# One-hot batches four ahead, and the mixer's product summed in the routing stage's PSUM

**Trace summary.** One profiled execution on the slowest core, in us unless ns is written; L12 is line 12 of the kernel. 1 busy time (PEld: TensorE's weight loads), 2 busy tenths in 40 slices (PEclk: granted clock), 3 DMA queues, 4 the chain that ended last, 5 costly groups with the idle time before them and its releaser, 6 DMA issues. The chain is left out here.

```text
span 4429.5 us, 70691 instructions
## 1 busy us (share of the span) xinstructions
PE 3750.2 (85%) x22183; PEld 3439.4 (78%) x22184; DVE 2180.4 (49%) x5278; ACT 786.3 (18%) x1404; POOL 1992.2 (45%) x1904
## 2 busy tenths in 40 slices
PE   0589989999998898868999999999868739999891
PEld 0489888888988888637999999999634639999891
DVE  5755455455545545354333333333242755565665
ACT  0210011011001101160111101111130523333331
POOL 2155555554565555206666666666200541111234
PEclk9888988998899999888999999999955559999995
DMA  4433333333333333335545444454312442111136
GB/s 123 135 125 105 116 119 113 109 121 116 106 118 118 111 108 122 128 134 181 184 158 187 158 167 167 160 187 154 111 49 88 142 138 76 59 59 59 54 95 186
DMA packets 247169, 547.79 MB, mean 124 GB/s; under 512 B 47007, under 2 KB 146451, under 8 KB 243515
## 3 DMA queue, kind: packets, MB, share of 16 engines
q0 software_dynamic: 92416, 254.60, 19.6%
q1 hardware_dynamic: 150309, 287.46, 17.9%
q10 hardware_dynamic: 4346, 4.80, 0.4%
HBM read 384.71 MB, written 161.96 MB: 123 GB/s over the span
## 5 line engine op out<-in xcount | busy, mean ns | idle before, releaser
L627 POOL DMA_INDIRECT sb_build_rows<-h,sb_build_idx x800 | 881.9, 1102 | 754.9 <-DVE sb_build_idx L810 552.3
L627 POOL DMA_INDIRECT sb_reload_rows<-h,sb_reload_idx x800 | 771.2, 964 | 506.0 <-DVE sb_reload_idx L810 285.0
L706 PE MATMUL ps_build_made<-sb_build_key_hot,sb_build_low_hot 128*128 128x98 f32 x3200 | 508.5, 329 | 125.8 <-DVE sb_build_key_hot L843 125.6
L706 PEld LDWEIGHTS ps_build_made<-sb_build_key_hot,sb_build_low_hot 128*128 128x128 f32 x3200 | 483.8, 241 | 143.3 <-DVE sb_build_key_hot L843 143.2
L720 PE MATMUL ps_reload_out<-sb_h,sb_reload_adj 128*128 128x256 f32 x2450 | 590.2, 393 | 0.0
L720 PEld LDWEIGHTS ps_reload_out<-sb_h,sb_reload_adj 128*128 128x128 f32 x2450 | 558.6, 304 | 19.0 <-issue 11.7
L720 PE MATMUL ps_build_out<-sb_h,sb_build_adj 128*128 128x256 f32 x2450 | 573.1, 390 | 0.0
L720 PEld LDWEIGHTS ps_build_out<-sb_h,sb_build_adj 128*128 128x128 f32 x2450 | 548.8, 305 | 0.0
L696 PE MATMUL ps_build_part<-sb_build_sel,sb_build_rows 128*128 128x64 f32 x3200 | 434.6, 295 | 40.7 <-DMA sb_build_rows<-h,sb_build_idx 29.1
L696 PEld LDWEIGHTS ps_build_part<-sb_build_sel,sb_build_rows 128*128 128x128 f32 x3200 | 428.2, 213 | 51.7 <-issue 48.2
L696 PEld LDWEIGHTS ps_reload_part<-sb_reload_sel,sb_reload_rows 128*128 128x128 f32 x3200 | 386.4, 193 | 13.0 <-issue 9.4
(11 more groups left out here) (316 smaller groups left out, 5234.5 us busy)
## 6 DMA issues: line engine op xcount, KB each, us to landing
adj<-sb_build_adj SPq DMA_DIRECT2D x200, 392.0 KB
sb_reload_adj<-adj SPq DMA_DIRECT2D x25, 3136.0 KB, 12.0
sb_raw<-W POOLq DMA_DIRECT2D x14, 1024.0 KB, 6.9
sb_ex_x<-routed SPq DMA_DIRECT2D x54, 256.0 KB
expert_out<-sb_ex_y SPq DMA_DIRECT2D x52, 256.0 KB, 2.2
sb_build_rows<-h,sb_build_idx POOLq DMA_INDIRECT x800, 2.8
sb_reload_rows<-h,sb_reload_idx POOLq DMA_INDIRECT x800, 2.8
h<-sb_h SPq DMA_DIRECT2D x98, 128.0 KB, 1.7
```

The source lines that it names most:

```text
L627: pool.indirect_dma_start(rows[:, s, c, :], None, d.h[:, :], bass.IndirectOffsetOnAxis(ap=idx[:, s, c:c + 1], axis=0)).then_inc(gathered[s ...
L706: last = nc.tensor.matmul(k.made[:, i % 2, q // (PB // 2), at:at + KEYS], k.low_hot[:, i % 2, q, :], k.key_hot[:, i % 2, q, :], start=True ...
```

**Old kernel.**

| what | value |
|---|---|
| median of three runs | 4411.08 us (4406.98 to 4416.02) |
| the profiled execution: its own time, its span | 4431.11 us, 4429.5 us |
| busy over the span | PE 85%, PEld 78%, DVE 49%, ACT 18%, POOL 45% |
| mean granted TensorE clock | 0.883 |
| PE before the products of one-hot batches (L706) | idle 125.8 us, of which 125.6 us ended by DVE |
| DMA | 547.79 MB, mean 124 GB/s |

**Computes.**

```python
def _hconv(x, src, dst, ew, w1, b1, w2, b2, g, b):
    h = jax.nn.relu(x @ w1 + b1)
    msg = ew[:, None] * h[src]
    agg = jax.ops.segment_sum(msg, dst, num_segments=x.shape[0])
    h = agg @ w2 + b2
    return jax.nn.relu(_bn(h, g, b))

# gnn(x): relu(bn(hconv2(relu(bn(hconv1(x))))) + x)
# mix(x): q, k, v = split(x @ w_qkv); k, v instance-normed per head
#         dots = k^T v over all nodes; out = (q @ dots / n) @ w_out + b_out
xn = _layernorm(x, axis=-1)
x = x + gnn(xn) + mix(xn)
# ffn: softmax of xt @ Wr + br, top 2 of 8 experts, each layernorm, W1, gelu, W2
x = x + ffn(_layernorm(x, axis=-1))
return x
```

**Change tried.** In the build convolution the buffers of one-hot batches grow from two to four. Four batches are made ahead of the loop, and each of a tile's 8 steps then makes one batch, four ahead of its use, where steps 0 to 2 made 2, 3 and 3 before. The fields that they are made from are kept as bf16 keys and fp32 weights. The load of the second convolution's first weights moves from the start stage to the first batch norm, into the space of these fields.

The second batch norm no longer computes `x_mixed`. The routing stage loads `x` and a block of `xT`; for each tile TensorE sums the product of `xT` with `w_mix` and the turned features, now an ordinary matmul by the identity, in one PSUM region; ScalarE adds `b_out` as it stages the features, in two instructions of 128 columns where there was one of 256.

```diff
-HOT_AT = {0: (0, 1), 1: (2, 3, 4), 2: (5, 6, 7)}
+AHEAD = 4
...
-                act.wait_ge(k.built, t * BATCHES + (i + 3))
+                act.wait_ge(k.built, t * BATCHES + (i + AHEAD + 1))
...
-                    last = nc.tensor.matmul(k.made[:, i % 2, q // (PB // 2), at:at + KEYS], k.low_hot[:, i % 2, q, :],
-                                            k.key_hot[:, i % 2, q, :], start=True, stop=True)
+                    last = nc.tensor.matmul(k.made[:, i % 2, q // (PB // 2), at:at + KEYS], k.low_hot[:, i % AHEAD, q, :],
+                                            k.key_hot[:, i % AHEAD, q, :], start=True, stop=True)
...
             def hot(t, i):
 
-                s = i % 2
+                s = i % AHEAD
...
-                dve.sem_inc(k.built, 2)
+                dve.sem_inc(k.built, AHEAD)
+                for i in range(AHEAD):
+                    hot(0, i)
                 with dve.Fori(0, T) as t:
                     for j in range(G):
                         select(t * G + (j + 1), (j + 1) % SLOTS)
-                        for i in HOT_AT.get(j, ()):
-                            hot(t, i)
+                        hot(t, AHEAD + j)
                         add(t * G + j, j)
                     add_dense(t)
...
-                pe.wait_ge(mix_out, CB)
-                pe.wait_ge(xT_loaded, 16)
-                for t in range(NT):
-                    if t >= 2:
-                        pe.wait_ge(mix_added, t - 1)
-                    nc.tensor.matmul(mixed_psum[:, t % 2, 0:C], m.ones[0:1, :], m.b_out[0:1, :], start=True, stop=False)
-                    for c in range(CB):
-                        last = nc.tensor.matmul(mixed_psum[:, t % 2, 0:C], xT[:, t, c, :], m.w_mix[:, c, :], start=False, stop=c == CB - 1)
-                    last.then_inc(mixed, 1)
...
-                for t in range(NT):
-                    n = TAIL if t == NT - 1 else P
-                    dve.wait_ge(mixed, t + 1)
-                    dve.wait_ge(x_loaded[t % slots], t // slots * 16 + 16)
-                    nc.vector.tensor_tensor(x[0:n, t % slots, :], mixed_psum[0:n, t % 2, 0:C], x[0:n, t % slots, :], ALU.add)\
-                        .then_inc(mix_added, 1)
...
             def turn(k, s):
+                sp.wait_ge(gnn_turned, k * BT + 2 * BT)
+                load_xT(k + 2, s)
                 store(k, s)
...
-            def turn_gnn(k):
+            def turn_gnn(k, s):
+                pe.wait_ge(xT_loaded[s], (k - s) * 8 + 16)
                 for j in range(BT):
                     pe.wait_ge(staged, k * BT + j + 1)
 
                     pe.wait_ge(joined, k * BT + bank_end(j))
                     out = acc[:, j // 2, j % 2, :]
                     for c in range(CB):
-                        last = nc.tensor.transpose(out[:, c * P:(c + 1) * P], gT_tile[:, j, c, :], m.ident[:, :])
+                        nc.tensor.matmul(out, xT[:, s, j, c, :], m.w_mix[:, c, :], start=c == 0, stop=False, skip_group_check=True)
+                    for c in range(CB):
+                        last = nc.tensor.matmul(out[:, c * P:(c + 1) * P], gT_tile[:, j, c, :], m.ident[:, :], start=False,
+                                                stop=c == CB - 1, skip_group_check=True)
                     last.then_inc(gnn_turned, 1)
...
-                    nc.scalar.activation(gT_tile[:, j, :, :], m.agg[:, :, at], ACT.Copy).then_inc(staged, 1)
+                    for b in range(CB):
+                        last = nc.scalar.activation(gT_tile[:, j, b, :], m.agg[:, b, at], ACT.Identity, bias=m.b_out[:, b:b + 1])
+                    last.then_inc(staged, 1)
...
-                        m.fields = bsb("fields", [P, 3, PAIRS])
+                        m.keys = bsb("keys", [P, 2, PAIRS + AHEAD * PB], BF16)
+                        m.pair_ew = bsb("pair_ew", [P, PAIRS + AHEAD * PB])
```

More of the change, by code:

```diff
@@ L43 @@
 assert FAST * GC <= NCH and SLOTS == 4 and G % SLOTS == 0 and NT % (G - 1) == 0
-HOT_AT = {0: (0, 1), 1: (2, 3, 4), 2: (5, 6, 7)}
+AHEAD = 4
+assert BATCHES == G and BATCHES % AHEAD == 0 and PAIRS + AHEAD * PB <= RUNS * P
 BUILD_AT = {1: (0, 1, 2), 2: (3, 4, 5), 3: (6, 7)}
@@ L314, in _ @@
             dve.wait_ge(fields_out, RUNS)
-            step(nc.vector.tensor_scalar(m.fields[:, 2, :], m.fields[:, 2, :], good[:, :], None, ALU.mult))
+            step(nc.vector.tensor_scalar(m.pair_ew[:, :], m.pair_ew[:, :], good[:, :], None, ALU.mult))
         @block.sync
@@ L374, in _ @@
                 act.wait_ge(fields_turned, k + 1)
-                n = min(P, PAIRS - k * P)
+                n = min(P, PAIRS + AHEAD * PB - k * P)
                 turned_fields = fields_psum[:, k % 2, 0:3 * P].rearrange("p (f e) -> p f e", f=3)
-                act.activation(m.fields[:, :, k * P:k * P + n], turned_fields[:, :, 0:n], ACT.Copy).then_inc(fields_out, 1)
+                act.activation(m.keys[:, :, k * P:k * P + n], turned_fields[:, 0:2, 0:n], ACT.Copy)
+                act.activation(m.pair_ew[:, k * P:k * P + n], turned_fields[:, 2, 0:n], ACT.Copy).then_inc(fields_out, 1)
         @block.gpsimd
@@ L834, in field @@
                 def field(f, width):
-                    return m.fields[:, f:f + 1, pairs].squeeze(1).unsqueeze(2).to_broadcast([P, PB, width])
+                    part = m.pair_ew[:, pairs] if f == 2 else m.keys[:, f:f + 1, pairs].squeeze(1)
+                    return part.unsqueeze(2).to_broadcast([P, PB, width])
                 def steps(width):
@@ L963, in build_parts @@
     k = Named()
-    k.low_hot = sb("low_hot", [P, 2, PB, P])
-    k.key_hot = sb("key_hot", [P, 2, PB, KEYS])
+    k.low_hot = sb("low_hot", [P, AHEAD, PB, P])
+    k.key_hot = sb("key_hot", [P, AHEAD, PB, KEYS])
     k.made = ps("made", [P, 2, 2, NODE_CHUNK])
@@ L1026, in batch_norm_stage @@
         if mixing:
-            slots = 4
             xT = sb("xT", [P, NT, CB, P])
             w_q, w_out = sb("w_q", [P, INNER // P, C]), sb("w_out", [P, INNER // P, C])
[L1030 to L1033, removed]
+            mix_loaded, xT_loaded = sem("mix_loaded"), sem("xT_loaded")
             mid_psum = ps("mid_psum", [P, 2, NODE_CHUNK])
@@ L1045, in _ @@
             def _(sp):
+                sp.dma_start(m.w1[:, :, :], d.cw1[1].rearrange("(c p) n -> p c n", p=P)).then_inc(blanked, 16)
+                sp.dma_start(m.b1c[:, :], d.cb1[1].to_broadcast([P, C])).then_inc(blanked, 16)
                 sp.wait_ge(cleared, 1)
@@ L1048, in _ @@
                     blank(sp, d, zeros, tile, blanked)
-                sp.wait_ge(blanked, 16 * (MAX_TILES // 2))
+                sp.wait_ge(blanked, 16 * (MAX_TILES // 2 + 2))
             @block.gpsimd
@@ L1207, in route_stage @@
         x = sb("x", [P, 2, BT, C])
+        xT = sb("xT", [P, 2, BT, CB, P])
         xn = sb("xn", [P, 2, BT, C])
@@ L1245, in route_stage @@
         x_loaded, sent = [sem("x_loaded0"), sem("x_loaded1")], [sem("sent0"), sem("sent1")]
+        xT_loaded = [sem("xT_loaded0"), sem("xT_loaded1")]
         block = ctx.enter_context(nc.Block())
@@ L1258, in load, with load_xT @@
             def load(k, s):
-                sp.dma_start(x[:, s, 0:BT - 1, :], d.x_mixed[bass.ds(k * (BT * P), (BT - 1) * P), :].rearrange("(t p) c -> p t c", p=P))\
+                sp.dma_start(x[:, s, 0:BT - 1, :], d.x[bass.ds(k * (BT * P), (BT - 1) * P), :].rearrange("(t p) c -> p t c", p=P))\
                     .then_inc(x_loaded[s], 16)
                 n = TAIL if isinstance(k, int) and k == NBLK - 1 else P
-                sp.dma_start(x[0:n, s, BT - 1, :], d.x_mixed[bass.ds(k * (BT * P) + (BT - 1) * P, n), :]).then_inc(x_loaded[s], 16)
+                sp.dma_start(x[0:n, s, BT - 1, :], d.x[bass.ds(k * (BT * P) + (BT - 1) * P, n), :]).then_inc(x_loaded[s], 16)
+            def load_xT(k, s):
+                sp.dma_start(xT[:, s, :, :, :].rearrange("p j c n -> p j (c n)"), d.xT[:, bass.ds(k * BT, BT), :]).then_inc(xT_loaded[s], 16)
             def store(k, s):
@@ L1278, in turn @@
                 load(k + 2, s)
+            load_xT(0, 0)
             load(0, 0)
+            load_xT(1, 1)
             load(1, 1)
@@ L1349, in route @@
                 if more:
-                    turn_gnn(k + 1)
+                    turn_gnn(k + 1, 1 - s)
                 turn(0)
@@ L1364, in route @@
                 nc.tensor.matmul(counts[:, BT * NX:2 * BT * NX], all_ones[:, :], both_picked, start=True, stop=True).then_inc(count_ready, 1)
-            turn_gnn(0)
+            turn_gnn(0, 0)
             tiles(pe, route, count=NBLK)
@@ L1850, in build @@
         m.b1 = sb("b1", [P, HB, NX])
-        m.b_out = sb("b_out", [1, C])
+        m.b_out = sb("b_out", [P, CB])
         loads = [(m.wr[:, :, :], d.Wr.rearrange("(c p) e -> p c e", p=P)), (m.br[:, :], d.br),
@@ L1870, in build @@
                     fsb, _, _ = make_tools(nc, first)
-                    m.w1, m.b1c = fsb("w1", [P, CB, C]), fsb("b1c", [P, C])
                     m.w2 = [fsb("w2_first", [P, CB, C]), w2_last]
```

(9 more changed lines are left out.)

**After the run.** The kernel now needs 5.4% less time.

The kernel after takes 4170.38 us (median of four runs, 4168.29 to 4173.17) against 4409.03 us for the kernel before on the same chips: a ratio of 0.9458, 95% interval 0.9442 to 0.9474, so 239 us less. The profiled execution of the kernel after took 4173.17 us. The profiled one of the kernel before took 4431.11 us, some 20 us above its median, so differences between the two traces sum to 258 us, not to 239.

The account below looks back on a forecast made before the run. The prediction took TensorE to bound the build stage, and neither engine to fill routing, whose chain is serial. From 4411 us it took 160 (build) and 85 (net, product's move), giving 4166 us, range 4100 to 4245.

Parts of the forecast that it names:

- The waits for one-hot batches: Build stage: nearly all TensorE idle before one-hot products, within 5.3 us per tile, goes; waits alone give about 105 us.
- the clock would rise with them: Build stage: granted clock rises from 0.88, since the reload stage, busy 99.5% of its time, is granted 1.00.
- a possible 185: Build stage: waits and clock together, 25 x 7.5 = 185 us; the forecast took 160 us.
- The end of the second batch norm: Second batch norm: the tail of 49 products goes, VectorE's 128.5 us waiting and 20.7 working, 149 us on the path.
- The price in routing: Routing stage: the moved product is charged 65 us over seven blocks, as the stage's chain is serial.
- the price of an instruction: Routing: 0.52 us each at half clock, so 2.6 us per tile, 18 us per block, or 9 at full clock.
- 6 us of each block hidden: Routing: about 6 us of a block's added TensorE work should hide behind the counting before it.
- The way to end slower that the prediction named: Build keeps 64.9 us per tile, half-clock routing costs 25 us or more a block: about 4437 us; slower 0.04.

**Why the prediction was right.**

The forecast was 4166 us and the kernel takes 4170.4. Its mechanisms hold, but the agreement to 4 us is partly luck: two terms were too cautious, one cost was not foreseen, and these nearly cancel; the gain of the first stage alone is known only to some 20 us.

**The waits for one-hot batches.** The prediction said that TensorE bounds the first convolution, that nearly all of its waits for VectorE's batches would go, and that the clock would rise with them; it took 160 us of a possible 185. The stage became 172 us shorter (1634 to 1462 us), and with this part of the change alone 173 us. This is the main cause of the measured gain: with this part alone the kernel took 4282.2 us, 131 us less, and with the other part alone, the move of the mixer's product, 4320.6 us, 92 us less. The idle before the products of batches fell from 125.8 to 8.1 us. TensorE's busy time for the products and the gathered parts fell from 943 to 865 us with the same instructions, as the granted clock went from 0.88 to 0.93; so the clock's share, 78 us, is nearly as large as that of the waits, 95 us after the new ones are taken off. The clock did not reach the 1.00 of the second convolution, and a wait for the next selection grew from 6 to 28 us, because the first batch that VectorE makes in a tile waits for TensorE's first product of it (142 us idle before these batches in all) and holds back the add and the selection behind it. Where the same four buffers were filled within the tile, these two were 6 and 0.9 us. What counts is when the batches are made, more than the number of buffers: with four buffers but each tile's batches made in its own first three steps, 87 us of waits and a clock of 0.89 came back, and 122 of the 172 us were lost. Whether the lead or the even spread over the steps does it was not separated.

**The end of the second batch norm.** The prediction read its price as VectorE's waits plus its work, 149 us on the path; 147.4 us went. With the bias left out of it, the old end still took 117 us, held by SyncE's queue, in which each load of `x` waits until the store ahead of it has landed, 2.4 us per tile. So a shorter product would have taken away some 32 us there, and no more. Moving the sum into the routing stage removes both the product's own time there and this queue of loads and stores.

**The price in routing.** The prediction charged 65 us and 40 us were paid; with the product left out the stage fell from 242 to 200 us, so this is all the product's. The step that was mis-sized is the price of an instruction: 0.52 us, read from a stretch at the half clock, with 6 us of each block hidden. In the kernel after the clock does not stay there. The timeline of the first block in routing:

```profile
3122.64 2.08 PE L1321 MATMUL ps_rt_acc<-sb_w_mix,sb_rt_xT 128*128 128x256 f32 x4 [46.94 <-DMA sb_rt_xT<-xT]
...
3127.63 1.03 PE L1321 MATMUL ps_rt_acc<-sb_w_mix,sb_rt_xT 128*128 128x256 f32 x4
3128.49 0.61 PE L1323 MATMUL ps_rt_acc<-sb_ident,sb_rt_gT_tile 128*128 128x128 f32 x4
```

The four product instructions of a tile take 2.08 us in the block's first tile, behind 46.94 us of idle time, and 1.03 us from the third tile on: the granted clock is 0.50 (1.2 GHz) from 3122.6 to 3127.3 us and 1.00 (2.4 GHz) from 3127.6 to 3134 us. The mean clock of the stage went from 0.53 to 0.68, so the logits behind the product got quicker as well (352 to 315 ns for an instruction). A block grew by 40 / 7 = 5.7 us where 65 / 7 = 9.3 us were charged. The 6 us of a block that were to hide behind the counting do not show: with the product TensorE is busy 41.6 us longer in the stage than without it (155.9 and 114.3 us), and the stage is 41.7 us longer. So the lower price of an instruction made up for work that was to be hidden and was not.

**What was not foreseen.** The second convolution, with unchanged code, became 24 us longer (1128 to 1153 us). The kernel with only the build part shows it (1157 us), the one with only the mixer part does not (1126 us), and with four buffers but no batches ahead it is gone again (1125 us). Ten added instructions of VectorE ahead of its loop, with nothing else changed, made it 1145 us and the kernel 17 us longer (ratio 1.0046, 1.0027 to 1.0065). The change puts fourteen instructions more into VectorE's program ahead of that loop: twelve for the four batches made ahead, and two in the first loop. A wait in the second loop that ends by no engine's work stays at its place of the program, so it comes 10 or 14 instructions earlier in the loop, and it grows: from 12 us in all to 36 us with the ten, and to 43 us in the kernel after. TensorE's idle time before the gathered parts there rose with it, from 5.2 to 18.6 and 22.4 us. A shift of fourteen with nothing else changed was not run.

In sum: 172 + 147 - 40 - 24 = 255 us, and 6 us less in the experts and the combination, against 258 us between the traces, so some 3 us were lost in the stretches between. The profiled execution of before lay 22 us above its median and that of after 3 us, which accounts for the step from 258 to the 239 us of the medians.

The way to end slower that the prediction named, batches that hold back the add and so the gathers, and routing at half clock, did not come. The batches do hold back the add, at the price of the 28 us of waits for selections, but TensorE's wait for gathered rows stayed at 29.2 us.

**What to carry to other kernels.**

Where one engine feeds another in bursts, look at what the fed engine finds at the start of a period: a lead of half a period, made evenly, took away waits of 118 us, and the same buffers with neither lead nor even spread only 39 us of them. A wait of TensorE can cost more than its length where the granted clock of the stretch is below 1.00: here 95 us less idle came with 78 us less busy time for the same matmuls. A step that exists to pass data through memory can be worth moving into the next stage's accumulation even if the same products are paid again: here 147 us went and 40 us came back. When a stage whose code is untouched changes its time, look at whether its loop has moved in the engine's program.

**What the runs showed of the hardware that was not expected.**

VectorE's loop in the second convolution has 322 instructions a turn, those for registers and branches counted. Each of the 11 times that it branches back it stops for 5 to 7 us at its head, with nothing that it waits for. In each of these turns it stops once more, for 1.0 to 1.3 us in the kernel before, 3.3 to 3.4 us with ten instructions put ahead of the loop and 3.9 to 4.0 us in the kernel after, 31, 21 and 17 instructions behind the sum that ends the turn before. The ten instructions cost the kernel 17 us. The first convolution's loop, of 207 to 209 instructions, has gaps of at most 0.4 us at its head. The Trainium skill, "Runtime: NRT & Kernel Launch", section "Instruction fetch mechanics", says that instructions are fetched in blocks of 256 and that a taken branch whose target isn't at hand forces a fetch before execution can go on. An estimate by that page: a loop of 320 instructions lies in two or three blocks, according to where it begins. The traces agree with a stop at the loop's head and one that moves with the position; no run here shows the size of a block.

TensorE's clock stood at 0.50 through 100 us in which the engine was busy all the time, in the old end of the batch norm, where two of a tile's six instructions are of one row. With those two left out it was granted 0.67 in a stretch in which the engine was busy 29 of 40 us, and in routing the same four products of 256 columns ran at the upper level from the third tile of the first block on (granted clock 1.00). What in the stretch decides this was not tried further.
